# The last three steps of an attention spread among the batches of the experts that follow

## The diff under test

Attention 0 now runs steps 0 to 17 alone. The parts of steps 18, 19 and 20 are called between the batches of the experts, on PE, ScalarE and VectorE, from batch 0 to batch 11. The block tables are made for each half by itself, after batches 6 to 9 and 18 to 21. Within a batch the hidden rows are turned after the next batch's gate and up products, and the down product is made one batch later. The second half's zero writes are issued between routed loads 4 to 11. The shared batches use fewer PSUM banks (bank 2 and 3 for gate and up, bank 4 for down), since the attention's parts use others. GpSimd's program is the same but for one count. Other counts of semaphores follow.

```diff
-TABLES_AT = 0
+TABLES_AT = (6, 18)
-FIRST_SHIFT = 8
+FIRST_SHIFT = 12
+        def table_part(n):
+            return [(h, n - TABLES_AT[h]) for h in range(HALVES) if 0 <= n - TABLES_AT[h] < 4]
...
@@ sync engine
-            for h in range(HALVES):
-                sp.wait_ge(s_tab, h + 1)
-                for e in range(0, E0, 4):
-                    zero_tails(h * E0 + e, 4)
+            sp.wait_ge(s_tab, 1)
+            for e in range(0, E0, 4):
+                zero_tails(e, 4)
...
-            sp.wait_ge(s_tab, 4)
+            sp.wait_ge(layers[0]["vp"], GROUPS)
+            sp.wait_ge(layers[0]["qp"], GROUPS)
+            sp.wait_ge(s_tab, 3)
             for m in range(RTB):
                 if m == HRTB:
                     sp.wait_ge(s_tail[1], E0 * 16)
                     sp.wait_ge(s_scat[1], HTILES * TOPK0 * 16)
+                    sp.wait_ge(s_tab, 6)
                 load_rows(m)
+                if m == 4:
+                    sp.wait_ge(s_tab, 4)
+                if 4 <= m < 4 + E0 // 8:
+                    for e in (0, 4):
+                        zero_tails(E0 + (m - 4) * 8 + e, 4)
...
@@ PE
-                slots(step, FULL if L else STEPS)
+                slots(step, FULL)
...
-                        if n > 1:
+                        if 0 < n <= SHB:
+                            pe.wait_ge(b_h, 2 * (n - 1) + h + 1)
+                        elif n > SHB + 1:
                             pe.wait_ge(b_h, 2 * (n - 2) + h + 1)
-                        out = bank[2 + 2 * (n % 2) + h]
+                        out = bank[(2 + 2 * (n % 2) if m >= 0 else 2) + h]
...
-                for n in range(NBT):
-                    turn_hidden(n)
+                for n in range(NBT + 1):
                     if n + 1 < NBT: gate_up(n + 1)
                     if n + 2 < NBT: turn_rows(n + 2)
-                    down(n)
-                    if TABLES_AT <= n < TABLES_AT + 4:
-                        block_tables(n - TABLES_AT)
+                    if n < NBT: turn_hidden(n)
+                    if n: down(n - 1)
+                    for h, part in table_part(n):
+                        pe.wait_ge(b_htc, n + 1)
+                        block_tables(h, part)
+                    if n == 0: step(FULL, *has_group(FULL), "attn"); step(FULL, *has_group(FULL), "turn")
+                    if n == 1: step(FULL, *has_group(FULL), "out"); step(FULL, *has_group(FULL), "logits")
+                    if n == 3: step(FULL, *has_group(FULL), "rank")
+                    if n == 5: step(FULL + 1, *has_group(FULL + 1), "turn"); step(FULL + 1, *has_group(FULL + 1), "rank")
+                    if n == 6: step(FULL + 1, *has_group(FULL + 1), "logits")
+                    if n == 10: step(FULL + 2, *has_group(FULL + 2), "rank")
...
@@ ScalarE
+                    if n == 0: step(FULL, *has_group(FULL), "attn"); step(FULL, *has_group(FULL), "turn")
+                    if n == 1: step(FULL, *has_group(FULL), "logits")
+                    if n == 4: step(FULL, *has_group(FULL), "norm")
+                    if n == 5: step(FULL + 1, *has_group(FULL + 1), "turn")
+                    if n == 6: step(FULL + 1, *has_group(FULL + 1), "logits")
...
@@ VectorE
                 hidden(0)
-                for n in range(NBT):
-                    copy_hidden(n)
+                for n in range(NBT + 1):
                     if n + 1 < NBT: hidden(n + 1)
+                    if n < NBT: copy_hidden(n)
                     m = n - SHB
-                    if m < 0:
-                        add_shared(n)
-                    if TABLES_AT <= n < TABLES_AT + 4:
-                        block_tables(n - TABLES_AT)
+                    if 0 < n <= SHB:
+                        add_shared(n - 1)
+                    for h, part in table_part(n):
+                        block_tables(h, part)
+                    if n == 1: step(FULL, *has_group(FULL), "resid")
+                    if n == 2: step(FULL, *has_group(FULL), "scores")
+                    if n == 3: step(FULL, *has_group(FULL), "ranks"); step(FULL, *has_group(FULL), "neg")
+                    if n == 4: step(FULL, *has_group(FULL), "keys"); step(FULL, *has_group(FULL), "picks")
+                    if n == 6: step(FULL + 1, *has_group(FULL + 1), "keys")
+                    if n == 7: step(FULL + 1, *has_group(FULL + 1), "scores")
+                    if n == 8: step(FULL + 1, *has_group(FULL + 1), "ranks")
+                    if n == 9: step(FULL + 1, *has_group(FULL + 1), "picks")
+                    if n == 11: step(FULL + 2, *has_group(FULL + 2), "keys")
```

More of the change, by code:

```diff
@@ L737, in late_tables, with block_tables @@
                 return pe.matmul(w[0:1, 256:256 + BLOCKS1], nblk1[0:E1, 3, h:h + 1], ends1[:, h, :], start=True, stop=True, skip_group_check=True)
-            def block_tables(part):
+            def block_tables(h, part):
+                mine = slice(h * BLOCKS, (h + 1) * BLOCKS)
                 if part == 0:
[L741 to L744, removed]
+                    pe.wait_ge(s_cum, (h + 1) * HGROUPS)
+                    mm = pe.matmul(w2[0:E0, h:h + 1], total[:, h, :], ones[:, 0:1], start=True, stop=True, skip_group_check=True)
@@ L745, in block_tables @@
                 elif part == 1:
[L746 to L749, removed]
+                    pe.wait_ge(s_nb, h * 6 + 5)
+                    pe.matmul(w2[0:E0, 4 + h:5 + h], blk[0:E0, B_LE:B_LE + E0], nblk[0:E0, 2, h:h + 1], start=True, stop=True, skip_group_check=True)
@@ L750, in block_tables @@
+                    mm = pe.matmul(w2[:, 128 + h * E0:128 + (h + 1) * E0], nblkP[:, h, :], blk[0:E0, B_LT:B_BASE], start=True, stop=True, skip_group_check=True)
                 elif part == 2:
-                    pe.wait_ge(s_nb, 4 + 2 * HALVES)
-                    mm = pe.matmul(w2[0:1, 0:HALVES * BLOCKS], one[0:E0, 0:1], work2[0:E0, 0, 0:HALVES * BLOCKS], start=True, stop=True, skip_group_check=True)
-                else:
[L754 to L757, removed]
+                    pe.wait_ge(s_nb, h * 6 + 6)
@@ L758, in block_tables, with experts @@
+                    mm = pe.matmul(w2[0:1, mine], one[0:E0, 0:1], work2[0:E0, 0, mine], start=True, stop=True, skip_group_check=True)
+                else:
+                    pe.wait_ge(s_tab, (2, 5)[h])
+                    mm = pe.matmul(w2[0:1, mine], nblk[0:E0, 3, h:h + 1], work2[0:E0, 0, mine], start=True, stop=True, skip_group_check=True)
                 mm.then_inc(s_cnt, 1)
-            def experts():
+            def experts(step):
+                S = layers[0]
                 pe.wait_ge(s_wexp, N_EXP)
+                pe.wait_ge(S["probs"], GROUPS * 4)
+                pe.wait_ge(S["pt_copied"], GROUPS * 4)
+                pe.wait_ge(S["o_done"], GROUPS * 2)
@@ L777, in gate_up @@
                     pe.wait_ge(b_xtc, n + 1)
-                    if m == 0:
-                        pe.wait_ge(s_tab, HALVES + 1)
+                    if m in (0, HRTB):
+                        pe.wait_ge(s_tab, (2, 5)[m // HRTB])
                     if m >= 0:
                         offsets[m] = registers(pe, tabW, m * NB, NB, (E0 - 1) * WROW)
+                    if n == SHB + 1:
+                        pe.wait_ge(s_key, GROUPS)
+                        pe.wait_ge(b_yc, SHB - 1)
                     for h in range(2):
-                        if n > 1:
+                        if 0 < n <= SHB:
+                            pe.wait_ge(b_h, 2 * (n - 1) + h + 1)
+                        elif n > SHB + 1:
                             pe.wait_ge(b_h, 2 * (n - 2) + h + 1)
-                        out = bank[2 + 2 * (n % 2) + h]
+                        out = bank[(2 + 2 * (n % 2) if m >= 0 else 2) + h]
                         if m < 0:
@@ L795, in turn_hidden @@
                     pe.wait_ge(b_h, 2 * n + 2)
[L796 to L801, removed]
+                    for h, part in table_part(n - 1):
+                        pe.wait_ge((s_nb, s_nb, s_tab, s_tab)[part], h * 6 + (1, 6)[part] if part < 2 else (part, 3 + part)[h])
                     if n:
@@ L812, in down @@
                         pe.wait_ge(b_yc, n)
+                    if n == SHB - 1:
+                        pe.wait_ge(S["lg_read"], GROUPS)
                     for b in range(NB):
                         if m < 0:
-                            mm = pe.matmul(bank[7][:, b // 2 * P:(b // 2 + 1) * P], hT[0:I0, n % 2, b, :],
+                            mm = pe.matmul(bank[4 if n < SHB - 1 else 7][:, b // 2 * P:(b // 2 + 1) * P], hT[0:I0, n % 2, b, :],
                                            wexp[0:I0, E0 + b % 2, 2 * I0:WROW], start=b % 2 == 0, stop=b % 2 == 1, skip_group_check=True)
@@ L894, in late_experts @@
                 down(NBLOCKS1 - 1)
-            attention(0)
-            experts()
+            experts(attention(0))
             late_experts(attention(1))
@@ L1048, in gate @@
                         act.activation(hs[:, n % 2, 2 * h:2 * h + 2, :],
```

(48 more changed lines are left out.)

## What the kernel has to compute

```python
x = x + jnp.tanh(g_xattn[0]) * _L0_xattn_ref(_layernorm(x), ctx, ctx, ...)  # 16 heads, band of 32
x = x + jnp.tanh(g_ffn[0])   * _L0_ffn_ref(_layernorm(x), ...)              # 64 experts, 8 per token, 2 shared
x = x + jnp.tanh(g_xattn[1]) * _L1_xattn_ref(_layernorm(x), ctx, ctx, ...)
x = x + jnp.tanh(g_ffn[1])   * _L1_ffn_ref(_layernorm(x), ...)              # 8 experts, 2 per token

def _L0_ffn_ref(x, ...):                       # H = 128, I = 88, E = 64
    scores = sigmoid(x @ gate_w.T)
    choice = scores + gate_bias                # 4 of 8 groups by the sum of their best two,
    rw = ...                                   # then the 8 best experts; weights scaled to sum 2.5
    routed = sum_e rw[:, e] * (silu(x @ Wg[e].T) * (x @ Wu[e].T)) @ Wd[e].T
    shared = (silu(x @ Sg.T) * (x @ Su.T)) @ Sd.T      # 176 inner numbers, for every token
    return routed + shared
```

## Baseline

| what | before |
|---|---|
| measured, median of 3 | 1666.4 us (1664.81 to 1668.28) |
| the profiled execution's own time | 1660.81 us |
| its span | 1659.0 us |
| PE busy | 1105.9 us (67%) |
| VectorE / ScalarE / GpSimd busy | 741.2 / 610.5 / 672.1 us |
| scatters, L1743 | 256, 966 ns each, 247.4 us |
| chain that ended last | PE 49%, another core or an unknown queue 21%, issue 12%, DVE 8% |

### Its profile

The page is one execution under the profiler, slowest core; times in us unless marked ns, Lnnn a source line. Parts: engine busy times, 40 slices in busy tenths (PEclk is TensorE's granted clock), DMA queues, the critical chain, the costliest instruction groups (busy, mean ns, idle before and its releaser), DMA issues.

```text
span 1659.0 us, 28026 instructions
## 1 busy us (share of the span) xinstructions
PE 1105.9 (67%) x8822; PEld 924.2 (56%) x8822; DVE 741.2 (45%) x2639; ACT 610.5 (37%) x1501; POOL 672.1 (41%) x751
## 2 busy tenths in 40 slices
PE   5877677684201189999287676267688776799870
PEld 3656455463101169999287666145566555689870
DVE  4655454454100067777064334254555753333332
ACT  3644343331000025555143333154344443466540
POOL 1044343536777400000714454654455545520526
PEclk9977677765555599999688777586666776699995
DMA  6333532301122124665344444222211111222322
GB/s 170 84 90 102 169 102 66 104 23 45 60 66 66 49 69 135 169 172 166 89 137 143 126 129 128 85 79 61 73 55 45 54 37 36 66 87 76 97 72 70
DMA packets 251200, 151.48 MB, mean 91 GB/s; under 512 B 56194, under 2 KB 236594, under 8 KB 251058
## 3 DMA queue, kind: packets, MB, share of 16 engines
q1 hardware_dynamic: 164722, 68.91, 15.1%
q0 software_dynamic: 20480, 41.98, 8.3%
q10 hardware_dynamic: 65856, 38.81, 7.8%
HBM read 77.24 MB, written 72.35 MB: 90 GB/s over the span
## 4 chain that ended last, share of the span: by engine, by line
PE 49%; another core or an unknown queue 21%; issue 12%; DVE 8%; ACT 5%; POOL 2%; DMA 1%; SPq 0%; DVEq 0%; POOLq 0%; ACTq 0%
PE bank L790 6%; PE bank L818 5%; PE bank L870 4%; PE bank L860 4%; PE bank L603 4%; PE bank L568 4%; PE bank L590 4%; PE bank L805 2%; PE bank L640 2%; PE bank L772 2%; PE bank L579 2%; POOL late_rows L1783 2%; PE bank L574 2%; PE bank L619 2%
## 5 line engine op out<-in xcount | busy, mean ns | idle before, releaser
L1743 POOL DMA_INDIRECT expert_rows<-xn2T,slot x256 | 247.4, 966 | 87.6 <-issue 81.9
L1762 POOL DMA_INDIRECT xn2T<-expert_results,slot x128 | 121.8, 952 | 296.2 <-DMA expert_results<-arena 220.1
L1788 POOL TENSOR_SCALAR ve<-mv 128x2 f32<-128x2 f32 (+2 forms) x53 | 12.0, 226 | 405.6 <-DVE mv L1225 260.5
L1048 ACT ACTIVATE arena<-bank 128x176 f32<-128x176 f32 x224 | 69.3, 317 | 267.6 <-remote 163.1
L790 PE MATMUL bank<-wexp,arena 128*128 x768 | 146.3, 337 | 10.2 <-issue 10.2
L818 PE MATMUL bank<-wexp,arena 88*128 x768 | 111.7, 291 | 58.3 <-DVE arena L1540 57.7
L805 PE MATMUL bank<-cst,arena 128*88 128x128 f32 x448 | 72.7, 287 | 116.6 <-issue 97.9
L1540 DVE COPY arena<-bank 88x512 f32<-88x512 f32 x112 | 76.4, 682 | 163.4 <-remote 87.1
L942 ACT ACTIVATE work<-bank 128x512 f32<-128x512 f32 x128 | 76.7, 599 | 162.9 <-PE bank L590 108.1
L818 PEld LDWEIGHTS bank<-wexp,arena 88*128 88x128 f32 x768 | 98.4, 200 | 67.8 <-issue 66.1
L1183 DVE TENSOR_REDUCE nmax<-bank 128x8 fp32r<-128x512 f32 x128 | 85.1, 674 | 112.3 <-remote 64.5
(11 more groups left out here) (212 smaller groups left out, 2372.4 us busy)
## 6 DMA issues: line engine op xcount, KB each, us to landing
arena<-expert_rows SPq DMA_DIRECT2D x384, 64.0 KB
expert_results<-arena ACTq DMA_DIRECT2D x96, 256.0 KB
expert_rows<-zero SPq DMA_DIRECT2D x288, 64.0 KB
arena<-in_ctxT ACTq DMA_DIRECT2D x32, 256.0 KB
expert_rows<-xn2T,slot POOLq DMA_INDIRECT x320
xg<-expert_rows SPq DMA_DIRECT2D x80, 64.0 KB
expert_results<-yb ACTq DMA_DIRECT2D x20, 256.0 KB
wx<-in_mix SPq DMA_DIRECT2D x16, 256.0 KB
```

Source lines behind the costliest of these rows:

```text
L1743: pool.indirect_dma_start(xs, bass.IndirectOffsetOnAxis(ap=slot[:, t, k:k + 1], axis=0), xn2all[:, t, :].bitcast(I32), None).then_inc(s_sc ...
L1762: pool.indirect_dma_start(rows[:, k, :].bitcast(I32), None, ys, bass.IndirectOffsetOnAxis(ap=slot[:, t, k:k + 1], axis=0)).then_inc(ready, 16)
```

## Forecast, written ahead of the run

The prediction took GpSimd's back-to-back scatters, with instructions arriving late behind them, as the bound where the change acts, not PE or arithmetic. Sum: 1666 - 28 (routed start) - 6 (down product) + 2 (tail writes) = 1634 us, range 1604 to 1664.

## Timing with the edit

About level: a run takes 0.49% more time than it did.

| what | before | after |
|---|---|---|
| measured on the same chips, median of 42 runs each | 1670.99 us | 1680.17 us |
| ratio, 95% interval | | 1.0049 [1.0032, 1.0065] |
| the profiled execution's own time | 1660.81 us | 1676.35 us |
| its span | 1659.0 us | 1674.5 us |
| PE busy | 1105.9 us | 1122.2 us |

What follows compares the result with a forecast made beforehand.

Steps and rivals of the forecast that it cites:

- the price of the tail writes: Beside the routed loads: the second half's 64 tail writes, now issued there, may cost 2 us.
- The start of the routed batches: End of the shared batches: routed batches start near 595 instead of 623 us, 28 us saved.
- the scatters run dry: GpSimd among shared batches: groups 13 to 15's keys come at batches 4, 6, 11, so scatters pause from about 507 us.
- The thirteen batches: Shared batches after the last scatter, before the change: 2.7 to 3.3 us each, up to about 623 us.
- instructions that arrive late: Shared batches under GpSimd's scatters: engines idle, by 5.27 and 27.32 us on VectorE, because instructions arrive late behind the scatters.
- The down product a batch later: Routed batches: the delay removes 0.05 to 0.1 us of waits on VectorE's copy in each of 96, some 6 us.
- The forecast's other way: Starved stretch lasts while scatters do, last 48 (61 us) stand behind the present end: about 1690 us; slower by over 0.2%: 0.13.

## Afterwards

### Why the forecast of a faster kernel was wrong

**Main cause.** The second half's 64 zero writes were put into the sync engine's queue beside the loads of the routed rows. Each issue takes that queue 0.5 us; with them a batch's issues took 7.55 us, where PE needs 3.1. Ten routed batches took 57.5 us instead of 32.2. PE waited 13.1 us for its rows, and was busy 42.5 us instead of 32.2 at a granted clock of 0.82 instead of 1.00. That 25.3 us is more than the change had won. With everything of the change kept and only these writes issued by the idle GpSimd, the ten batches took 35.6 us and the ratio to the kernel before went from 1.0049 to 0.9868; the last 3.4 us of the 25.3 belong to the rest of the change. With these writes alone moved in the kernel before, it was 1.0181; and 64 added writes of one row each, with hardly any bytes, cost 20 us on top of a kernel that had spread its zero writes out.

**The failed step: the price of the tail writes.** The forecast gave these zero writes 2 us, without a working; they cost 22 us in the first ten routed batches (57.5 against 35.6), and 24 by routed batch 48. It looked at the transfers and at PE and never counted the issues of the sync engine: four loads took it 1.9 us plus a table read, so of 3.1 us a batch only about 0.7 were free, and eight writes need over 4. The trace of the kernel before had the timeline of that queue, and one look would have given 0.5 us an issue: behind the last scatter, from 584 to 603 us, zero writes start every 0.50 us, with 0.83 us between one set of four and the next. The Trainium skill, page "Perfetto Trace Analysis", section "What 'DMA-bound' means", names this case: the track of the issuing engine is solid with DMA slices, and such a slice is the making of descriptors, not data movement. The trace agrees: eight zero writes fill 4.22 us and the loads follow 0.8 us later, behind their table read, while the transfers landed 1.5 us after issue (median). The same page's advice to balance issues over the engines that can make them ("DMA Optimizations") held for GpSimd, which was idle (0.9868), and failed for ScalarE, which was needed each batch (1.0101). With GpSimd issuing, the kernel would take some 1649 us on the chips of the forecast (0.9868 x 1671, an estimate), inside the range of 1604 to 1664: without this step the forecast would have held, though by 22 us of gain and not by 32.

**The start of the routed batches: right in direction, too large.** The forecast saw that the shared batches stand still while GpSimd scatters back to back, and that the attention's pieces would make the scatters run dry; it put the gain at 28 us, and 15.5 came. Two sizes were off. The long pause of GpSimd began at 557 us after a short one from 528 to 537, not at 507: shared batches 0 to 4 ran at full pace up to 413 us, so the keys of group 13 came already at 421 us and those of group 14 at 537, and their scatters kept the stall going. And the last group's 16 scatters (583 to 605 us) held up the last shared batch and the first routed one, which took 13.0 and 10.8 us instead of 3 to 4. The thirteen batches that the forecast read as 2.7 to 3.3 us each were also not all so quick: of the twelve steps between them before, two took 5.0 and 5.2 us. That scatters are what holds the engines was tested: with the second half's scatters put off until the shared batches were over, routed batch 0 came at 456 us instead of 613, and the routed batches stood still in their place.

**What holds the engines there stays open.** The forecast called it instructions that arrive late. The runs show only that it goes with scatters at 1.26 us each without a pause, and that it strikes PE, ScalarE, VectorE and the sync engine alike. Slow loading of the program's code isn't seen: the view of the DMA queues of the kernel before has no packet of an instruction queue from 445 to 585 us, through most of the stall, and one that came in the midst of it in the kernel after, at 512 us, took 0.97 us, against 0.96 to 1.38 for those of its size from 615 to 658 us. The Trainium skill, page "SBUF — State Buffer", section "Who interferes with whom", has one kind of contention among the engines, the port pair that VectorE and GpSimd share; by its table PE and ScalarE share theirs with nobody. The trace doesn't fit that as an explanation: from 480 to 500 us PE executed nothing and ScalarE three instructions. No run here told instructions that are handed on late from late semaphores or something else.

**The down product a batch later: right for the first half only.** The forecast had 6 us over 96 batches, 0.05 to 0.1 us in each. From routed batch 10 to 48 a batch went from 3.19 to 3.11 us, 3.1 us won over 38 batches; the kernel with GpSimd issuing took the same 3.12. For the second half the traces show no gain: its batches took 246.4 us before, and 252.8 and 249.1 in the changed kernel and with GpSimd issuing. In the trace before, PE waited there 54 us for VectorE's copy of the hidden rows; in the trace after it waited 38 us for ScalarE and 42 for nothing that the profile names.

**The forecast's other way, 1690 us,** was that the last keys come late and the last 48 scatters stand behind the present end; it gave no working for the 1690. The scatters did end 37 us later (605 instead of 567), but the first half's rows never waited for them. The loss came from where the forecast had seen 2 us.

### What to carry to other kernels

Before work is moved onto an engine that "only issues", sum its issues in a period, each with its register and table instructions, against the period of the engine that sets the pace: here 0.5 us an issue and 3.1 us a batch left room for one more, not for eight. Spreading such writes helps only as far as the queue has room over the whole stage; an engine that is idle through the stage is the place, if it is truly idle. And where two stalls lie one behind the other, moving work out of the first into the second can lose what it wins.

### What the runs showed that I had not expected

Indirect DMAs that GpSimd sends back to back, one every 1.26 us, slow all the other engines: from 480 to 500 us of the kernel after, PE executed nothing, VectorE two instructions and ScalarE three. The stall doesn't begin with the first of them: in the kernel after they start at 403 us, PE was still busy 7.8 us from 403 to 413 and 3.4 us in the ten after; in the kernel with the second half's scatters put off they start at 458 us, and PE was busy 5.8 us in the first 8 and 4.3 in the next 14. The sync engine is held too: three of its zero writes took 9.1 us there against 1.5 otherwise. Direct writes that GpSimd issued in fours, 2.3 us and then a pause of about 5, left PE busy 19.9 us in 20.

A DMA issue on the sync engine's queue took 0.5 us for 64 KB (128 rows) and 0.3 us for one row of 512 bytes. The first took its address from a register and the second had a fixed one, but the address isn't what makes the difference: 64 KB writes with fixed addresses, at 175 us in the kernel after, start every 0.48 us.

And the waits of PE understate a stall. Of the 25.3 us lost in ten batches 13.1 show as waits for loads; 10.3 show as longer busy time at the lower granted clock.
